# Attention in half-height products on the two row halves of the PE array, and the division by the sums moved to the projection

**Profiler page.** One profiled execution on the slowest core, in us unless ns is written; L12 is line 12 of the kernel. 1 busy time (PEld: TensorE's weight loads), 2 busy tenths in 40 slices (PEclk: granted clock), 3 DMA queues, 4 the chain that ended last, 5 costly groups with the idle time before them and its releaser, 6 DMA issues. The chain is left out here.

```text
span 1355.1 us, 23475 instructions; the slowest of 8 cores (1343.1 to 1355.1 us)
## 1 busy us (share of the span) xinstructions
PE 1297.0 (96%) x7832; PEld 1245.4 (92%) x7832; DVE 1041.5 (77%) x1991; ACT 996.7 (74%) x1497; POOL 509.3 (38%) x509
## 2 busy tenths in 40 slices
PE   7989998999999999999999999999998996999998
PEld 7989997999999999999999999999988996999988
DVE  7965775888888888888888888888875794555465
ACT  8855454888888888888888888888863694555432
POOL 0013323555555555555555555555564000000000
PEclk9998999999999999999999999999999898899989
DMA  6526875500501402303204005000218763101011
GB/s 178 148 69 211 275 249 189 108 5 6 111 5 20 96 8 36 80 5 67 48 6 95 20 6 111 5 8 5 75 43 240 198 175 75 31 23 35 1 36 53
DMA packets 114007, 106.86 MB, mean 79 GB/s; under 512 B 50108, under 2 KB 105386, under 8 KB 111872
## 3 DMA queue, kind: packets, MB, share of 16 engines
q1 hardware_dynamic: 113888, 105.36, 30.4%
HBM read 65.45 MB, written 37.16 MB: 76 GB/s over the span
## 5 line engine op out<-in xcount | busy, mean ns | idle before, releaser
L1362 POOL TENSOR_TENSOR a_e_lo<-a_e_full,a_e_hi 128x384 fp32r<-128x384 f32 x432 | 447.0, 1035 | 326.6 <-ACT a_e_hi L1383 323.8
L1478 DVE TENSOR_REDUCE a_mx_part<-acc 128x2 f32<-128x768 f32 x418 | 400.3, 958 | 103.2 <-PE acc L1623 93.6
L1405 ACT ACTIVATE a_e_full<-acc 128x768 f32<-128x768 f32 x432 | 350.5, 811 | 80.8 <-PE acc L1653 76.3
L1383 ACT ACTIVATE a_e_hi<-a_e_full 128x768 fp32r<-128x768 f32 x427 | 358.2, 839 | 1.5 <-issue 1.5
L1464 DVE TENSOR_TENSOR a_e_lo<-a_e_full,a_e_hi 128x384 fp32r<-128x384 f32 x432 | 252.4, 585 | 3.8 <-ACT a_e_hi L1383 3.8
L1668 PE MATMUL acc<-a_e_hi,a_v 128*97 128x384 f32 x864 | 228.3, 345 | 2.0 <-DVE a_e_lo L1464 2.0
L1668 PE MATMUL acc<-a_e_lo,a_v 128*97 128x384 f32 x864 | 220.6, 336 | 0.0
L1668 PEld LDWEIGHTS acc<-a_e_lo,a_v 128*97 128x97 f32 x864 | 140.0, 162 | 10.7
L1653 PE MATMUL acc<-h_q,h_k_hi 97*128 97x384 f32 x432 | 146.4, 339 | 3.1 <-DMA h_q<-a_mx_row 1.7
L1653 PE MATMUL acc<-a_q,w_hi 97*128 97x384 f32 x432 | 146.1, 338 | 1.0 <-DMA a_q<-a_mx_row 1.0
L1653 PE MATMUL acc<-h_q,h_k_lo 97*128 97x384 f32 x432 | 145.4, 336 | 0.0
(11 more groups left out here) (177 smaller groups left out, 2175.1 us busy)
## 6 DMA issues: line engine op xcount, KB each, us to landing
v<-n_v SPq DMA_DIRECT2D x6, 1152.0 KB, 6.2
a_v<-v SPq DMA_DIRECT2D x8, 864.0 KB, 16.5
local<-c_res SPq DMA_DIRECT2D x20, 315.0 KB
c_tap_raw<-in_taps SPq DMA_DIRECT2D x21, 265.8 KB
n_xc<-in_x SPq DMA_DIRECT2D x6, 576.0 KB, 6.3
n_lc<-local SPq DMA_DIRECT2D x6, 576.0 KB, 6.8
k_hi<-n_k_hi SPq DMA_DIRECT2D x6, 576.0 KB, 4.6
k_lo<-n_k_lo SPq DMA_DIRECT2D x6, 576.0 KB, 5.6
```

What stands on the lines that cost most here:

```text
L1362: pool.tensor_tensor(e_lo[:, e, 1], e_full[:, e, 1], f32(e_hi[:, e, 1]), ALU.subtract).then_inc(lo_pool, 1)
L1383: act.activation(e_hi[:, slot(par, n)], e_full[:, slot(par, n)], ACT.Copy).then_inc(e_hi_made, 1)
L1405: act.activation(e_full[:, slot(par, n)], ps_s[:, n % 2, :, 0:CHUNK], ACT.Exp, scale=float(HD) ** -0.5).then_inc(e_made, 1)
L1478: dve.tensor_reduce(mx_part[:, par, t, 2 * pair:2 * pair + 2], max_bank(h, u), AX.X, ALU.max).then_inc(mx_red[u % 2], 1)
```

**Old kernel.**

| what | value |
|---|---|
| median of 3 executions | 1356.15 us (1355.42 to 1460.49) |
| the profiled execution, its own time | 1356.78 us |
| its span (slowest core) | 1355.1 us, cores 1343.1 to 1355.1 |
| busy share of the span | PE 96%, PEld 92%, DVE 77%, ACT 74%, POOL 38% |
| granted TensorE clock, mean over cores | 0.977 to 0.986 |
| POOL low parts (one a step) | 432 |
| in the middle of attention, 200 us hold | 112 steps |

**Computes.**

```python
# x: (4, 384, 48, 48); 8 heads of 48 channels, N = 2304 tokens
local = batch_norm(depthwise_conv7x7(x))
x_norm = layernorm(x_flat)
q, k, v = split(x_norm @ qkv_w.T + qkv_b)
q = q + layernorm(local_flat)
attn = softmax(einsum('bhnd,bhmd->bhnm', q, k) * hd ** -0.5)
out = einsum('bhnm,bhmd->bhnd', attn, v)
out = x_flat + (out.reshape(B, N, C) @ proj_w.T + proj_b)
# then a second layer: depthwise 7x7, layernorm, 384 -> 1536, gelu, GRN, 1536 -> 384, residual
```

**Patch.**

- Scores and maxima: each product uses 48 or 49 rows of one half of the array's rows. Even key tiles lie on rows 0 to 47, odd ones on rows 64 to 111; q is held on both halves. High by high (with the row of the maximum), high by low and low by high become three products a half: six half-height score products a step in place of four, and two half-height maxima products in place of two of 96 rows.
- Values: each of the four products of 128 rows becomes two of 64 rows, with one PSUM bank for each half, so eight in place of four.
- The row of maxima goes from its tokens' layout to a row by DMA; the transpositions of it and of the output are gone. The two halves' sums are copied out by ScalarE and VectorE, added by GpSimd, shifted by DMA, and added again; output is stored channel by channel without the division, the row sums beside it.
- Projection: the heads are loaded by channels without transposition; VectorE inverts the row sums, a product of 72 rows spreads the inverse over channels, and VectorE multiplies.

```diff
@@ scores
-                for t in range(2):
-                    keys = slice((2 * r + t) * P, (2 * r + t + 1) * P)
-                    for part in (k_hi, k_lo):
-                        last = pe.matmul(ps_s[:, n % 2, t, 0:CHUNK], part[par][0:MROW + 1, keys], q[par][0:MROW + 1, cols],
-                                         start=part is k_hi, stop=part is k_lo)
-                last.then_inc(s_done, 1)
+                for side, rows in enumerate(ROWS_WITH_MAX):
+                    pe.matmul(ps_s[:, n % 2, side, 0:CHUNK], keys[par][rows, high], q_hi[par][rows, cols], start=True, stop=False)
+                for side, rows in enumerate(SIDE_ROWS):
+                    pe.matmul(ps_s[:, n % 2, side, 0:CHUNK], keys[par][rows, high], q_lo[par][rows, cols], start=False, stop=False)
+                for side, rows in enumerate(SIDE_ROWS):
+                    pe.matmul(ps_s[:, n % 2, side, 0:CHUNK], keys[par][rows, low], q_hi[par][rows, cols],
+                              start=False, stop=True).then_inc(s_done, 1)
@@ maxima
-                for half in range(2):
-                    k0 = (2 * pair + half) * CHUNK
-                    last = pe.matmul(bank[:, half], q[par][0:MROW, t * P:(t + 1) * P],
-                                     k_hi[par][0:MROW, k0:k0 + CHUNK], start=True, stop=True)
-                last.then_inc(mx_done[u % 2], 1)
+                k0 = pair * CHUNK
+                for side, rows in enumerate(SIDE_ROWS):
+                    pe.matmul(ps_m[:, side, 0:CHUNK], q_hi[par][rows, queries_of(t)], keys[par][rows, k0:k0 + CHUNK],
+                              start=True, stop=True).then_inc(mx_done[u % 2], 1)
@@ products
                 if r == 0:
-                    at_least(pe, o_out, h * NCH + c)
+                    at_least(pe, top_out, h * NCH + c)
+                    at_least(pe, bottom_out, h * NCH + c)
...
                 for j, part in enumerate((e_hi, e_lo)):
                     for t in range(2):
-                        last = pe.matmul(ps_o[0:ROW + 1, 0:CHUNK], v[:, par, 2 * r + t, 0:ROW + 1], part[:, slot(par, n), t],
-                                         start=r == 0 and j == 0 and t == 0, stop=r == PAIRS - 1 and j == 1 and t == 1)
-                last.then_inc(o_done, 1)
+                        for side, rows in enumerate(SIDE_HALF):
+                            last = pe.matmul(ps_o[side][0:ROW + 1, 0:CHUNK], v[rows, par, 2 * r + t, 0:ROW + 1], part[rows, slot(par, n), t],
+                                             start=r == 0 and j == 0 and t == 0, stop=r == PAIRS - 1 and j == 1 and t == 1)
+                            if j == 1 and t == 1:
+                                last.then_inc(o_done, 1)
@@ VectorE, end of a chunk (normalise and join are gone)
+            def take_bottom(h, c):
+
+                dve.wait_ge(o_done, SIDES * (h * STEPS + PAIRS * (c + 1)))
+                at_least(dve, added, h * NCH + c - 1)
+                dve.tensor_copy(o_bottom[:, c % 2], ps_o[1][0:ROW + 1, 0:CHUNK]).then_inc(bottom_out, 1)
@@ GpSimd
+            def add(h, c):
+
+                pool.wait_ge(top_out, h * NCH + c + 1)
+                pool.wait_ge(bottom_out, h * NCH + c + 1)
+                pool.tensor_tensor(o_top[:, c % 2], o_top[:, c % 2], o_bottom[:, c % 2], ALU.add).then_inc(added, 1)
+
+            def join(h, c):
+
+                pool.wait_ge(shifted, (h * NCH + c + 1) * 16)
+                pool.tensor_tensor(o_top[0:HD, c % 2], o_top[0:HD, c % 2], o_low[:, c % 2], ALU.add).then_inc(o_made, 1)
@@ the row of maxima
-                sp.dma_start(f32(q[h % 2][MROW:MROW + 1, c * CHUNK:(c + 1) * CHUNK]).rearrange(
-                    "o (t p) -> o t p", p=P), mx_row[:, c % 2]).then_inc(row_in[c], 16)
+                for row in (HD, UP + HD):
+                    sp.dma_start(f32(q_hi[h % 2][row:row + 1, c * CHUNK:(c + 1) * CHUNK]).rearrange("o (p t) -> o p t", t=TC),
+                                 f32(mx_neg[:, h % 2, c * TC:(c + 1) * TC]), allow_slow_non_contiguous=True).then_inc(row_in[c], 16)
@@ projection, TensorE and VectorE
-                    for t in range(T3):
-                        last = pe.transpose(ps_t[c][:, t * P:(t + 1) * P], heads[s % HELD][:, t, c * P:(c + 1) * P], ident[:])
-                    last.then_inc(turned, 1)
+                    pe.matmul(ps_t[c][:, 0:CHUNK], of_head[0:TOP_ROW, c * P:(c + 1) * P], inverse[0:TOP_ROW, s % 2],
+                              start=True, stop=True).then_inc(turned, 1)
...
+            def scale(s):
+
+                for t in range(CT):
+                    dve.wait_ge(turned, s * CT + t + 1)
+                    part = heads[s % HELD][:, t]
+                    dve.tensor_tensor(part, part, ps_t[t][:, 0:CHUNK], ALU.mult).then_inc(scaled, 1)
```

More of the change, by code:

```diff
@@ L23 @@
 HEADS, HD = 8, 48
+UP = P // 2
+LOWER, UPPER = slice(0, HD), slice(UP, UP + HD)
+SIDE_ROWS = (LOWER, UPPER)
+ROWS_WITH_MAX = (slice(0, HD + 1), slice(UP, UP + HD + 1))
+SIDE_HALF = (slice(0, UP), slice(UP, P))
+ONES_ROWS = (slice(32, UP), slice(UP + 32, P))
+HALF_KEYS = N // 2
 CHUNK = 384
@@ L700 @@
 class FirstHead:
[L703 removed]
+    COPY_K, STORE_K, COPY_Q, STORE_Q = 64, 32, 64, 32
     def __init__(self, nc, held, place, place_out):
[L707 removed]
+        self.q_hi, self.q_lo, self.keys = (place(f"h_{name}", [P, N], F32R) for name in ("q_hi", "q_lo", "keys"))
         self.q_hi_out, self.q_lo_out = (place_out(f"h_{name}", [P, 2, CT, CHUNK], F32R) for name in ("q_hi_out", "q_lo_out"))
@@ L825, in sync @@
                 at_least(sp, head.k_copied, s * head.COPY_K)
-                for part, into in ((k_hi, head.k_hi), (k_lo, head.k_lo)):
-                    for first_row in (0, HD):
-                        sp.dma_start(f32(into[first_row:first_row + HD, here]), f32(part[0:HD, s % 2, 0])).then_inc(head.k_copied, 16)
+                if s == 0:
+                    sp.wait_ge(head.rows_made, 2)
+                for low, part in enumerate((k_hi, k_lo)):
+                    tiles = f32(part[0:HD, s % 2, 0]).rearrange("d (a p) -> d a p", p=P)
+                    for first in (0, 1):
+                        side, at = (NT * s + first) % 2, low * HALF_KEYS + (NT * s + first) // 2 * P
+                        count = 2 - first
+                        sp.dma_start(f32(head.keys[SIDE_ROWS[side], at:at + count * P]).rearrange("d (a p) -> d a p", p=P),
+                                     tiles[:, first::2]).then_inc(head.k_copied, 16)
                 at_least(sp, k_stored, s * head.STORE_K)
@@ L838, in sync @@
                 sp.wait_ge(q_lo_made, (s + 1) * CT)
-                for part, first_row in ((q_hi, 0), (q_lo, HD)):
-                    sp.dma_start(f32(head.q[first_row:first_row + HD, here]), f32(part[0:HD, s % 2, 0])).then_inc(head.q_copied, 16)
+                for part, into in ((q_hi, head.q_hi), (q_lo, head.q_lo)):
+                    for rows in SIDE_ROWS:
+                        sp.dma_start(f32(into[rows, here]), f32(part[0:HD, s % 2, 0])).then_inc(head.q_copied, 16)
                 at_least(sp, q_stored, s * head.STORE_Q)
@@ L985, in scalar, with gpsimd @@
                     affine(l_full[:, s % 2, t], turn(1, s), t).then_inc(l_full_made, 1)
[L987 to L990, removed]
+    def gpsimd(pool, make_of_head):
+        for rows in ONES_ROWS:
+            pool.memset(f32(head.keys[rows, 0:HALF_KEYS]), 1.0).then_inc(head.rows_made, 1)
         pool.wait_ge(head.rows_made, 2)
@@ L993, in gpsimd @@
             z = it - 2
+            if it == 3:
+                local_stored.wait(pool)
+                make_of_head()
             if z >= 0:
@@ L1091, with attend_project_conv_stage @@
     chunks: int
-def attend_project_conv_stage(nc, ident, q_in, k_in, v_in, out, w, head, v_bias, p_bias, x, y, xc, near, far, w_next, consts, results, conv_args, acc,
+def attend_project_conv_stage(nc, ident, q_in, k_in, v_in, out, o_sums, place_res, place_q, place_w, w, head, v_bias, p_bias, x, y, xc, near, far, w_next, consts, results, conv_args, acc,
                               qkv, place_mx, nb=OWN):
@@ L1119, in attend_project_conv_stage @@
     HALF = STEPS // 2
-    TURN_O_AT = {PAIRS * c + PAIRS - 1 + LAG + 3: c for c in range(NCH)}
+    ADD_LATER, JOIN_LATER = LAG + 1, LAG + 6
     S = nb * NCH
@@ L1138, in attend_project_conv_stage @@
         conv = conv_programs(nc, ctx, near.tiles(), acc, "c1", y, *conv_args, w_next, consts, results, True)
-        q = [head.q, sb("q", [P, N], F32R)]
-        k_hi = [head.k_hi, w.hi[1]]
-        k_lo = [head.k_lo, w.lo[1]]
+        q_hi = [head.q_hi, sb("q_hi", [P, N], F32R)]
+        q_lo = [head.q_lo, w.hi[1]]
+        keys = [head.keys, w.lo[1]]
         v = sb("v", [P, 2, KT, ROW + 2], F32R)
@@ L1198, in attend_project_conv_stage, with by_side, queries_of, ended @@
         v_v = v_in.rearrange("b (t p) (h n) -> b h p t n", p=P, h=HEADS)
-        out_v = out.rearrange("b (c t p) (h d) -> b h c p t d", p=P, t=3, d=HD)
```

(98 more changed lines are left out.)

146 lines of the change are left out of this document (72 added, 74 removed).

**Predicted.** TensorE was taken to bound attention (199.4 of 200 us). From 1356 us, 65 came off for shorter steps and 8 were added for projection and first head's copies: 1299 us; the forecast was 1297, range 1255 to 1345.

**After the run.** The kernel now needs 16.7% more time.

The changed kernel takes 1582.64 us (median of 4, 1578.68 to 1605.39) against 1355.79 us for the kernel before: a ratio of 1.1668, 95% interval 1.1648 to 1.1688. It is 227 us slower. The ratio is taken without the executions of either kernel in which one die ran at a lower clock (1605.39 us here). The profiled execution spans 1577.0 us on its slowest core, and the cores' mean granted clock is 0.879 to 0.887, where it was 0.977 to 0.986.

The account below looks back on a forecast made before the run.

Parts of the forecast that it names:

- GpSimd's two additions a chunk fit its idle time: In attention, at each chunk's end: GpSimd's two new additions fit its idle time, with no time added for them.
- a longer chain after the last chunk: In the projection: sum, shift, store, load and inverse after the last chunk, part of the 8 us added.
- 8 us predicted for it and the first head's copies: Projection (transpositions swapped for VectorE multiplications, longer chain) and the first head's copies with more small packets: 8 us added.
- The step of 1.64 us: In attention: a step takes 1.64 us after the change, 0.15 less than before, over 432 steps.
- 65 were predicted: In attention: 432 steps, each 0.15 us shorter, save 65 us.
- TensorE's 1.58 and a margin: In attention: eight products of about 112 ns and eight of about 86 make 1.58 us; 1.64 us a step expected.
- The floor of 112 ns for a weight load: From the second convolution: loads of 126 columns set a floor near 112 ns for each product's weight load.
- this case, loads that overlap and ScalarE as the bound: In attention: if both halves' loads overlap too, ScalarE sets 1.56 us a step, time near 1265 us; no chance of its own.
- Its sum of 1299 us: Whole kernel: 1356 - 65 + 8 = 1299 us.
- The way to the other side that the prediction named: In attention: weight loads don't slip under products, 2.18 us a step, kernel 1530 us; held unlikely, slower in all 0.13.
- pairs of 272 ns: In attention: a pair of half-height products costs 112 + 160 ns if its load isn't hidden; eight pairs 2.18 us a step.

**Why the prediction was wrong.**

**The main cause of the 227 us.** At each of the 48 chunk ends GpSimd got two additions of 1.0 us, and they run against VectorE's low part, a subtraction with both inputs in SBUF. Cut to 8 of 384 columns, they gave 149 us back (1582.6 to 1433.5); with the loads of the next head moved out of the way too, their cut took the kernel from 1510.1 to 1326.9 us, 183 us. With them VectorE's low part had a mean of 806 and 832 ns over the run, without them 577 and 580. The low part suffers most from the second addition, with which GpSimd's own low part then stands back to back: the 28 that met it between 300 and 1000 us took 2.2 us each. The Trainium skill, in "SBUF — State Buffer", section "Who interferes with whom", says that "A DVE instruction with two SBUF inputs contends with a GpSimd instruction that reads SBUF". The trace agrees: a low part that began 0.2 us into a GpSimd addition took 2.20 us instead of 0.55 and ended 0.42 us after GpSimd's second operation.

**The step that failed: "GpSimd's two additions a chunk fit its idle time".** As a count this was true: GpSimd was busy 114 of 200 us before. It says nothing on what the additions do to the other engine while they run. VectorE had little room: with the additions cut and the loads moved it was busy 180 of 200 us, which leaves about 1.5 us in a chunk of 14.8 (an estimate from these two), and the additions make its nine low parts of a chunk some 2 us longer together. Its late maximum and its late copy of the bottom half then stop TensorE (waits of 1.24 and 1.06 us in one chunk), TensorE's clock drops from the 2.4 to the 1.2 GHz level after a stretch in which it was busy 2.08 of 4 us, and the next two steps take 2.1 and 2.3 us. A chunk of nine steps took 18.7 us with the additions, 14.8 with them cut, and 16.1 in the kernel before. How much of the 3.9 us is the clock's and how much the waits' own no run separates; the clock came back to 1.00 when the waits went. The kernel before with 96 such additions took 12 us longer, but 8 of these lie ahead of its first output store, where the edit also made GpSimd wait for stores of k and q; a chunk in the middle still took 16.1 us. Its low parts lost only 0.3 us where they met an addition, and TensorE, with ten products of 0.175 us a step, stayed the bound at the full clock. How much of the difference comes from the milder collision and how much from TensorE's longer step no run separates.

**A step that was missing: the shift is on GpSimd's path, and the queue ahead of it is long.** The prediction called the shift part of "a longer chain after the last chunk". This small DMA (72 KB) moves part of the sums to other rows for GpSimd's second addition. It comes 48 times, and once a head it stood behind 3.5 MB of loads for the next head. It usually lands in 2.1 us; then it took up to 19.8, and GpSimd, in order, made no low parts for up to 16.8 us. The trace of before showed the queue already: there an issue behind the loads took 11.9 us, but it was a store's, and no engine waited for it. With each head's load cut into five parts behind the stores the kernel took 1510.1 us in place of 1582.6, 73 us less, and with the additions cut it made 107 us (1433.5 to 1326.9). The two losses aren't independent: they make 149 and 107 us or 183 and 73, and 256 together. With only v cut into parts it made 18 us, as keys and q stood ahead of the shift too.

**The projection was mis-sized: 8 us predicted for it and the first head's copies, 27 measured for it alone.** From the last value product to VectorE's last output it took 66.5 us, not 39.1. Six reciprocals over 72 rows and 384 columns cost 2.54 us each on VectorE, and TensorE's products waited 25 us in this stage for the inverse's low part, which stands behind them (us in total, times, longest):

```profile
PE acc L1762 <- DVE a_inverse L1645: 25.1, 6, 8.1
```

This cost stayed in the fastest experiment (66.3 us). That run, with the additions cut and the loads moved, was 30 us faster than the kernel before: 59 us less in attention, 27 more here.

**The step of 1.64 us was met without the two losses, but partly by luck.** With the additions cut and the loads spread a chunk took 14.8 us, 1.65 a step, and attention 59 us less than before, where 65 were predicted. The prediction made its 1.64 of TensorE's 1.58 and a margin. The floor of 112 ns for a weight load, read from six loads in 0.67 us of the second convolution, doesn't add up over the two halves: a pair with both its loads took 0.175 us, as one full-height product did, so TensorE needed 1.40 us a step. The Trainium skill, in "TensorE: Matmul & The Clock Gate", section "The mechanism", has tiles in different row groups of the array overlap. The trace agrees, two half-height products together lasting 0.34 us like a single one. ScalarE set the pace (busy 190 of 200 us): nine exponentials 1.59 us apart and one copy of 0.49 us make the 14.8 us of a chunk. The prediction had named this case, loads that overlap and ScalarE as the bound, but with 1.56 us a step, as it left the copy at a chunk's end out. Its sum of 1299 us and its forecast of 1297 also differ by 2 us without a reason.

**The way to the other side that the prediction named didn't come.** It put the danger in pairs of 272 ns. Pairs were faster than forecast, and the loss came from engines that the sum had as idle or unchanged. The low clock isn't the products' doing either: with all of them at half height it was 1.00 in attention once the waits were gone.

**What to carry to other kernels.**

An engine's idle time isn't free room: ask what its new instruction shares with the engine that runs beside it, and place two-input SBUF work of GpSimd where VectorE reads PSUM: the reduction of the maxima, from PSUM, kept its 0.96 us beside GpSimd's work. No run here tried such a placing. When the bounding engine is made faster, a collision that its queue used to hide can come to the surface: 96 additions cost 3 to 4 us in the old schedule by an estimate, and 149 to 183 in the new one, where they also fell worse. A small DMA that an in-order engine waits for belongs ahead of the bulk loads of its queue, or the loads are cut to the gaps between such DMAs.

**What the runs showed of the hardware that was not expected.**

- Two half-height fp32r products of 384 columns, each with a weight load of 128 columns, took 0.175 us together; a full-height one took the same.
- What a GpSimd operation and VectorE's subtraction do to each other seems to hang on the order in which they begin. A subtraction that began at 650.10 us, before GpSimd's low part at 650.47, kept its 0.55 us; one that began 0.2 us into a GpSimd operation with a second one right behind it took 2.20. In the old schedule with added work a subtraction between two GpSimd operations took 0.87, and the second of these 1.34 instead of 1.03, so either engine can be the one that waits.
- VectorE's reciprocal took 2.54 us for 384 columns (72 rows), where a subtraction of as many (128 rows) took 0.55.
- An issue of a DMA can itself take 15.67 us on the queue when 3.5 MB of loads stand ahead of it.
